# Second buffers in the first stage, a cast on another engine, and more buffers and semaphores in the last stage

### Which function is being tuned?

```python
xn = _layernorm(x, axis=-1)
x = x + _L0_attn_ref(xn, ...) + _L0_ffn_ref(xn, ...)
# _layernorm: (x - m) / sqrt(v + 1e-5), m and v over the row
# _L0_attn_ref: y = attention(rms_norm(xn)) @ Wo + xn   (16 heads, causal, relative bias)
#               return relu(rms_norm(y) @ W1) @ W2 + y
# _L0_ffn_ref: 8 experts of 1024 x 1024 and 2 null experts, softmax gate, top 2:
#               out = sum_e combine_w[t, e] * (xn @ expert_w[e] + expert_b[e])
```

### What does the change do?

Stage A has two square buffers and two sets of statistics columns, by the parity of the tile, each with its own key in the helper's bookkeeping; the other operations on the statistics are rewritten in the same way. The eight casts of 128x2048 from f32 to bf16 go from VectorE to GpSimd. In the last stage there are 8 buffers of each kind instead of 4; `x` loads take turns on four semaphores, slice loads on four others; slices of the first 1024 tokens name other keys than those of the last 1024; and the store is recorded without `ld`'s wait for the store before it. It stays in SyncE's list, at the same place.

```diff
@@ stage A, buffers @@
-    sqt = sb("sqt", (128, D), F32, st_a2)
-    st_s = sb("st_s", (128, 8), F32, st_a2)
+    sqt = [sb(f"sqt{i}", (128, D), F32, st_a2) for i in range(2)]
+    st_s = sb("st_s", (128, 16), F32, st_a2)
...
@@ stage A, loop over token tiles @@
         p = tt % 2
+        o = p * 8
+        sk = f"st_s{p}"
...
-        kb.op(V, lambda e, p=p: e.reduce_sum(st_s[:, 0:1], xt[p][:, :], axis=AX.X),
-              reads=(f"xt{p}",), writes=("st_s",))
-        kb.op(V, lambda e, p=p: e.tensor_tensor(sqt[:, :], xt[p][:, :],
+        kb.op(V, lambda e, p=p, o=o:
+              e.reduce_sum(st_s[:, o:o + 1], xt[p][:, :], axis=AX.X),
+              reads=(f"xt{p}",), writes=(sk,))
+        kb.op(V, lambda e, p=p: e.tensor_tensor(sqt[p][:, :], xt[p][:, :],
                                                 xt[p][:, :], ALU.mult),
-              reads=(f"xt{p}",), writes=("sqt",))
...
-        kb.op(S, lambda e: e.activation(st_s[:, 5:6], st_s[:, 4:5], AF.Ln,
-                                        bias=epsc[:, 0:1]),
-              reads=("st_s", "epsc"), writes=("st_s",))
+        kb.op(S, lambda e, o=o:
+              e.activation(st_s[:, o + 5:o + 6], st_s[:, o + 4:o + 5], AF.Ln,
+                           bias=epsc[:, 0:1]),
+              reads=(sk, "epsc"), writes=(sk,))
...
@@ end of stage A @@
     for c in range(8):
-        kb.op(V, lambda e, c=c: e.tensor_copy(XN16[c][:, :], XNF[c][:, :]),
+        kb.op(G, lambda e, c=c: e.tensor_copy(XN16[c][:, :], XNF[c][:, :]),
               reads=(f"xnf{c}",), writes=(f"xn16_{c}",))
     st_a2.close()
     kb.fence()
@@ second feed-forward matmul, store of the sums @@
             ld(acc_d[dout * 128:(dout + 1) * 128, t0c:t0c + T // 2],
                accw2[j][:, :], sem=f"qA{j}", reads=(f"acw2_{j}",),
-               writes=(f"accp{dout}",))
+               writes=(f"accp{dout}_{tp2}",))
@@ last stage @@
     kb.fence()
 
     st_d = ExitStack()
-    ND = 4
+    ND = 8
     xo = [sb(f"xo{i}", (128, D), F32, st_d) for i in range(ND)]
     ot = [sb(f"ot{i}", (128, D), F32, st_d) for i in range(ND)]
     asl = [sb(f"asl{i}", (128, D), F32, st_d) for i in range(ND)]
     for tt in range(NTT):
         p = tt % ND
-        ld(xo[p][:, :], x_d[tt * 128:(tt + 1) * 128, :], sem=f"qX{p % 2}",
+        hv = 0 if tt * 128 < T // 2 else 1
+        ld(xo[p][:, :], x_d[tt * 128:(tt + 1) * 128, :], sem=f"qX{p % 4}",
            writes=(f"xo{p}",))
+        kb.finish_queue(f"qX{p % 4}", [f"xo{p}"])
         src = A(acc_d, tt * 128,
                 [[T, 128], [128 * T, 8], [1, 128]])
         dst = A(asl[p], 0, [[D, 128], [128, 8], [1, 128]])
         kb.op("sync", lambda e, d=dst, s=src: e.dma_start(d, s),
-              reads=tuple(f"accp{c}" for c in range(8)), writes=(f"asl{p}",),
-              dma_sem=f"qX{p % 2}")
-        kb.finish_queue(f"qX{p % 2}", [f"xo{p}", f"asl{p}"])
+              reads=tuple(f"accp{c}_{hv}" for c in range(8)),
+              writes=(f"asl{p}",), dma_sem=f"qD{p % 4}")
+        kb.finish_queue(f"qD{p % 4}", [f"asl{p}"])
         for c in range(8):
             bk = 6 + (c % 2)
             sl = ((c // 2) % 2) * 128
@@ -1275,8 +1288,9 @@
                                   pb[bk][:, sl:sl + 128],
                                   xo[p][:, c * 128:(c + 1) * 128], ALU.add),
                   reads=(f"pb{bk}", f"xo{p}"), writes=(f"ot{p}",))
-        ld(out_d[tt * 128:(tt + 1) * 128, :], ot[p][:, :], sem="qOut",
-           reads=(f"ot{p}",), writes=("outd",))
+        kb.op("sync", lambda e, tt=tt, p=p:
+              e.dma_start(out_d[tt * 128:(tt + 1) * 128, :], ot[p][:, :]),
+              reads=(f"ot{p}",), writes=("outd",), dma_sem="qOut")
     st_d.close()
     kb.fence()
     kb.wait("sync", "qOut", kb.cnt["qOut"])
```

More of the change, by code:

```diff
@@ L396, in build_nc @@
[L396 to L402, removed]
+              reads=(f"xt{p}",), writes=(f"sqt{p}",))
@@ new lines, in build_nc @@
+        kb.op(V, lambda e, p=p, o=o:
+              e.reduce_sum(st_s[:, o + 1:o + 2], sqt[p][:, :], axis=AX.X),
+              reads=(f"sqt{p}",), writes=(sk,))
+        kb.op(V, lambda e, o=o:
+              e.tensor_scalar(st_s[:, o + 2:o + 3], st_s[:, o:o + 1], 1.0 / D,
+                              None, ALU.mult),
+              reads=(sk,), writes=(sk,))
+        kb.op(V, lambda e, o=o:
+              e.tensor_tensor(st_s[:, o + 3:o + 4], st_s[:, o + 2:o + 3],
+                              st_s[:, o + 2:o + 3], ALU.mult),
+              reads=(sk,), writes=(sk,))
@@ new lines, in build_nc @@
+        kb.op(V, lambda e, o=o:
+              e.tensor_scalar(st_s[:, o + 4:o + 5], st_s[:, o + 1:o + 2],
+                              1.0 / D, st_s[:, o + 3:o + 4],
+                              ALU.mult, ALU.subtract),
+              reads=(sk,), writes=(sk,))
+        kb.op(S, lambda e, o=o:
+              e.activation(st_s[:, o + 5:o + 6], st_s[:, o + 4:o + 5], AF.Ln,
+                           bias=epsc[:, 0:1]),
+              reads=(sk, "epsc"), writes=(sk,))
+        kb.op(S, lambda e, o=o:
+              e.activation(st_s[:, o + 6:o + 7], st_s[:, o + 5:o + 6], AF.Exp,
+                           scale=-0.5),
+              reads=(sk,), writes=(sk,))
@@ L403, in build_nc @@
+        kb.op(V, lambda e, p=p, o=o:
+              e.tensor_scalar(xnt[p][:, :], xt[p][:, :],
+                              st_s[:, o + 2:o + 3], st_s[:, o + 6:o + 7],
+                              ALU.subtract, ALU.mult),
+              reads=(f"xt{p}", sk), writes=(f"xnt{p}",))
         for c in range(8):
```

### Where does the old version spend its time?

The page is one execution under the profiler, slowest core; times in us unless marked ns, Lnnn a source line. Parts: engine busy times, 40 slices in busy tenths (PEclk is TensorE's granted clock), DMA queues, the critical chain, the costliest instruction groups (busy, mean ns, idle before and its releaser), DMA issues.

```text
span 3086.0 us, 27185 instructions; the slowest of 8 cores (3056.2 to 3086.0 us)
## 1 busy us (share of the span) xinstructions
PE 2301.9 (75%) x7955; PEld 795.4 (26%) x7955; DVE 809.9 (26%) x1557; ACT 601.2 (19%) x1075; POOL 645.7 (21%) x756
## 2 busy tenths in 40 slices
PE   1226999999587677769999999995548988998422
PEld 0111344444122222222222222222103323332111
DVE  3663444444434444421111111112240000000121
ACT  0000000000002221125565646561002200210000
POOL 0001077777232211000000000002315501420000
PEclk9997899999688765565885858787659999999655
DMA  1111122233222110000011010003419722431234
GB/s 33 50 32 20 24 40 35 35 42 82 62 23 20 14 11 8 4 14 14 11 18 18 11 17 14 11 11 92 140 39 122 97 66 66 57 55 55 89 123 130
DMA packets 137139, 139.14 MB, mean 45 GB/s; under 512 B 46320, under 2 KB 116976, under 8 KB 133882
## 3 DMA queue, kind: packets, MB, share of 16 engines
q0 software_dynamic: 96320, 61.39, 15.6%
q1 hardware_dynamic: 40682, 76.00, 7.6%
HBM read 160.80 MB, written 33.69 MB: 63 GB/s over the span
## 4 chain that ended last, share of the span: by engine, by line
PE 64%; DVE 11%; issue 10%; DMA 7%; ACT 6%; POOL 2%; DVEq 1%; SPq 0%; ACTq 0%; POOLq 0%
PE pb L614 7%; PE pb L1174 7%; PE s L1009 6%; PE s L1003 6%; PE pb L962 5%; PE pb L742 4%; PE pb L845 3%; DMA asl<-accscr 3%; PE pb4b L1193 3%; ACT pt L1016 2%; PE pb5b L614 2%; PE pb7b L1193 2%; PE pb4b L614 2%; PE pb7b L614 2%; PE pb6b L614 2%
## 5 line engine op out<-in xcount | busy, mean ns | idle before, releaser
L1016 ACT ACTIVATE pt<-s 128x512 bf16<-128x512 f32 (+3 forms) x640 | 336.6, 533 | 351.3 <-PE s L1009 344.8
L1003 PE MATMUL s<-tst,Jmat 128*128 128x512 bf16 (+3 forms) x640 | 277.3, 433 | 37.4 <-ACT pt L1016 28.4
L1009 PE MATMUL s<-q,k 64*128 64x512 bf16 (+3 forms) x640 | 276.7, 432 | 0.0
L647 POOL TENSOR_TENSOR acc<-acc,mtmp 128x2048 f32<-128x2048 f32 x56 | 253.7, 4530 | 102.9 <-DVE mtmp L637 102.9
L1174 PE MATMUL pb<-k,ws 128*128 128x512 bf16 x1024 | 240.4, 383 | 30.0 <-DMA ws<-W 20.4
L614 PE MATMUL pb<-xn,we 128*128 128x512 bf16 x1024 | 233.1, 381 | 5.3 <-DVE cwb L587 0.3
L924 DVE CAST bc<-pbc 64x512 bf16<-64x512 f32 x64 | 43.7, 682 | 642.7 <-PE pbc L919 642.7
L962 PE MATMUL pb<-pt,vtl 128*65 128x512 bf16 (+3 forms) x640 | 204.4, 424 | 7.4 <-ACT pt L1016 0.3
L264 POOL DMA_DIRECT2D ws<-W x264 | 139.9, 572 | 319.7 <-PE pb L1174 256.6
L264 POOL DMA_DIRECT2D tst<-cscr x16 | 8.6, 540 | 697.5 <-PE s L1009 565.0
L1215 DVE TENSOR_TENSOR acw<-acw,pb4b 128x512 f32<-128x512 f32 x8 | 5.5, 688 | 556.7 <-PE pb7b L1193 379.0
(11 more groups left out here) (260 smaller groups left out, 2890.3 us busy)
## 6 DMA issues: line engine op xcount, KB each, us to landing
ws<-W POOLq DMA_DIRECT2D x264, 64.0 KB, 2.7
we<-ew POOLq DMA_DIRECT2D x128, 128.0 KB, 5.8
xt<-x SPq DMA_DIRECT2D x16, 512.0 KB, 3.8
accscr<-acc SPq DMA_DIRECT2D x8, 1024.0 KB, 3.9
tst<-cscr POOLq DMA_DIRECT2D x16, 512.0 KB, 5.7
accw<-accscr SPq DMA_DIRECT2D x8, 1024.0 KB, 6.8
accscr<-accw SPq DMA_DIRECT2D x8, 1024.0 KB, 4.7
acw<-accscr SPq DMA_DIRECT2D x16, 512.0 KB, 4.5
```

The lines of the kernel that those rows point to most:

```text
L647: e.tensor_tensor(ACC[dout][:, :], ACC[dout][:, :], mtmp[mp][:, :], ALU.add),
L1003: e.matmul(s16[sbk][:, so:so + w], Jmat[:, :], Tst[par][:, j0:j0 + w], start=True, stop=False),
L1009: e.matmul(s16[sbk][:, 0:w], K16[c][po:po + 64, kt * 128:(kt + 1) * 128], Q16[c][po:po + 64, q:q + w], start=False, stop=True),
L1016: e.activation(Pt[pslot][:, jc:jc + w2], s16[sbk][:, 0:w2], AF.Exp),
```

### How fast was the old version?

| | |
|---|---|
| median of 2 runs | 3101.15 us (3085.39 to 3116.91) |
| the profiled execution's own time | 3087.52 us |
| its span, slowest core | 3086.0 us |
| spans of the 8 cores | 3056.2 to 3086.0 us |
| TensorE (PE) busy | 2301.9 us, 75% |
| VectorE (DVE) busy | 809.9 us, 26% |
| ScalarE (ACT) busy | 601.2 us, 19% |
| GpSimd (POOL) busy | 645.7 us, 21% |

### What happened to the run time?

Run time stayed within half a per cent, down by 0.39%.

The changed kernel took 3079.82 us (median of 43 executions, 3064.32 to 3280.08), the kernel before 3096.51 us (median of 42). The ratio is 0.9961, with a 95% interval of 0.9943 to 0.998: 12 us faster, small but outside the noise. The two medians, 17 us apart, count all executions, while every ratio, and every mean over cores further down, leaves out those in which cores of one die ran slower than the others at a lower granted clock.

What follows compares the result with a forecast made beforehand. No stage the change touches was taken to be bound by what it adds, but the casts lie on the path. 3101 + 13 for the casts - 1 for the last stage = 3113 us, stated as 3110 us, range 3086 to 3132.

Steps and rivals of the forecast that it cites:

- A second set of statistics removes no wait: 0 us.: Stage A: VectorE's order is kept, so its 0.79 us wait for ScalarE in each tile stays; 0 us counted.
- The casts lie on the path: 7 to 27 us more, most likely 13.: End of stage A: eight casts on GpSimd, 2 to 4.5 us each, 16 to 36 us in place of 9.16.
- they still come after the last tile, all in a row: End of stage A: on GpSimd the eight casts still follow the last tile in sequence, 16 to 36 us.
- In the last stage 0 to -2 us.: Last stage, 16 tiles: the store still stands ahead of the next loads, so eight buffers can't fill early; 0 to -2 us.
- whatever stands behind the fence: After stage A: everything there starts after the casts, at 230.51 us; only the last stage gets a term, 0 to -2 us.
- The base: Whole kernel before the change: the sum starts from 3101 us; the two runs before lie 31 us apart.

### Why was the prediction wrong?

The forecast was about 9 us slower (3110 us, 3086 to 3132); the kernel took 3079.82 us and was 12 us faster, ratio 0.9961 (0.9943 to 0.998). The sum held one real cost, too large, and lacked the gain.

**Main cause.** The change moved the bf16 casts to GpSimd. By this the helper's list of waits ahead of 24 VectorE multiplies in the stage that makes queries, keys and values came out in another order: the wait for TensorE first, the wait for VectorE's own last result last. One wait is then handled while the multiply still runs, and the multiplies start 0.79 instead of 0.86 us apart. That saves 1.6 us in the loop directly. The larger part comes from the granted TensorE clock, whose falls and rises then meet other work. In the profiled executions the median core took 695.4 instead of 720.2 us for attention, a stage of 16 equal heads: the second one took 42.1 us on all eight cores (clock mostly 1.00) instead of 56.9 us on six (clock 0.50). Swapping the two names in the old kernel's list of reads, and nothing else, gave 0.9952 (0.9927 to 0.9978): the whole gain. The changed kernel with the old wait order took 1.0026 (0.9992 to 1.0059) of the time before. That the clock's course, and not the saved time, carries most of it is shown by the changed kernel with attention made 0.18 us later: ratio 1.0 (0.9971 to 1.0029), and a mean span of a core of 3070.3 us, against 3054.1 changed and 3068.0 before.

**"A second set of statistics removes no wait: 0 us."** Right: ScalarE's functions still made VectorE wait 0.79 us in each tile.

**"The casts lie on the path: 7 to 27 us more, most likely 13."** The direction was right, the size was not. The price was taken from an addition of two f32 arrays on GpSimd, 4.53 us; the cast with one input measured 1.84 us, against 1.15 us on VectorE. The Trainium skill, page "GPSIMD Engine Reference", section "4.1 Engine selection", calls one-input work there roughly line-rate and two-input work about twice as slow as on VectorE; here the cast took 1.6 times VectorE's time, and no run has the same addition on VectorE. On GpSimd itself the two-input addition costs 2.5 times the cast. And "they still come after the last tile, all in a row" was wrong: GpSimd has its own list, and the first cast started 3.1 us ahead of VectorE's last copy. The stage grew from 185.5 to 188.0 us: 2.5 us in place of 13, which is 10 us of the miss of 30 us.

**"In the last stage 0 to -2 us."** Right within 0.3 us: 199.2 us before and 199.5 us after in the median core. The store waits for its own tile's last add and stands ahead of the next loads in SyncE's list, so eight buffers are filled no earlier than four.

**The step that failed** was an unspoken one: that whatever stands behind the fence keeps its time. The sum held only the edited places. But an engine name is also an input of the helper's bookkeeping, which rewrote the waits of 24 multiplies behind the gate and the experts, and the attention stage turned out to react to 0.2 us. What the sum put at nothing there outweighed all that it held: a core's mean span fell by 13.9 us, although the casts cost 2.5 us.

**The base.** The sum started from 3101 us, the median of two executions; 42 gave 3096.51. That is 5 us of the miss of 30 us; with the 10 us of the casts it makes half of it, and the other half is the gain that the sum did not hold.

**What stays open.** Taking the wait order back raised the mean span of a core by 7.0 of the 13.9 us that the change had gained, though it gave back all of the slowest core's gain; with the casts on VectorE it was 7.4 us. So about half of the mean's gain stays when only the second set of statistics, the buffers, keys and semaphores of the last stage are changed, although the stages that they edit got no faster. The two shares don't add up either, since the wait order alone gave 14.9 us. Kernels made from the changed one reach the first multiply some 0.2 to 0.3 us earlier, also where the waits ahead of it are the same, and this may shift the clock's course once more; neither its cause nor its share was isolated.

### What carries over to other kernels?

When one engine's wait list holds its own last result and another engine's older result, write the older one first: 0.07 us here in front of each of 24 multiplies (three of every four; the first of a group waits for TensorE anyway). When an operation moves to another engine, look at the waits of everything that reads its output, not only at the operation. And where TensorE's granted clock goes between 0.50 and 1.00 within a stage, a difference of some tenths of a per cent between two kernels may be a shift of the work against the clock: compare the granted clock and the span of each stage on all cores before crediting an edit, and try the same kernel with a shift of 0.2 us.

### What did the runs show of the hardware?

- A shift of 0.18 us in front of a 700 us stage changed it from 695.4 to 719.9 us (median core). The 56.9 us head and the 42.1 us head hold the same work, and the cores of one execution mostly went the same way: the second head ran at 0.50 throughout on six of eight before, on none after, and on seven of eight with the shift. Only one execution of each kernel was profiled.
- Once down at that point, the clock stayed at 0.50 for 68 us (42.3 to 110.5 us into attention) while TensorE was busy for all of a 23 us window; when it fell 0.2 us later against the work, it was back at 1.00 after 10.2 us (42.5 to 52.7), and TensorE was then busy for 19.8 to 21.4 of 23 us.
- The Trainium skill, page "TensorE: Matmul & The Clock Gate", section "What's actually happening", gives the clock gate just two rates, 1.2 and 2.4 GHz, and says that what watches the activity runs freely and isn't reset by a kernel's start. The traces agree as far as they go: granted clocks were only 0.50 and 1.00, and a shift of the work by 0.2 us changed which heads met a fall.
- A wait that is handled after an instruction has ended costs VectorE about 0.07 us here; handled while the instruction runs, it costs nothing (0.86 and 0.79 us from start to start).
